# One full-width POOL add for q and k of a tile in place of two half-width adds, with the engines' orders planned anew

### What is the reference?

```python
# x: 4 sequences of 1024 tokens, 128 wide, fp32
def _layer(x, wqkv, qs, ksc, wo, lg, lb, w1, b1, w2, b2):      # 8 heads of 64, inner 512
    q, k, v = jnp.split(shift_token(x) @ wqkv, 3, axis=-1)      # then split into heads
    q, k = l2norm(q) * qs, l2norm(k) * ksc
    q = q * cos * scale + rotate_half(q) * sin * scale          # the rope
    k = k * cos / scale + rotate_half(k) * sin / scale
    x = x + local_attention(q, k, v) @ wo                       # windows of 64, looking back one
    h = layernorm(shift_token(x)) * lg + lb
    a, g = jnp.split(h @ w1 + b1, 2, axis=-1)
    return x + (a * gelu(g)) @ w2 + b2

ffn = lambda x: two _layers, one after the other
x = x + 0.5 * ffn(layernorm(x))
x = x + causal_attention(layernorm(x) @ W_qkv)                  # one head of 128, softmax over the past
x = x + 0.5 * ffn(layernorm(x))
```

### What was edited?

The two stages `add_q` and `add_k` of a tile, each a 128x512 add on POOL that waits for its own products, become one stage `rope_sum`, a 128x1024 add that waits for the products of q and of k. The next tile's products of q and of k both wait for that one add. In the planner the costs of a dozen stages and the biases are other numbers, so that the lists of all engines and the banks come out differently.

```diff
         source += [("i_norm", *INPUT[n - 2]) if n >= 2 else None]
-        add("i_stats", s, g, "DVE", 1040, source, age)
+        add("i_stats", s, g, "DVE", 1300, source, age)
         add("i_rstd", s, g, "POOL", 1400, [("i_stats", s, g)], age)
...
                                        lane("q", lane2), lane("k", lane2), lane("v", lane2)], age, ["xT"])
-        add("hi", s, m, "ACT", 370, [("xT", s, m)], age)
-        add("lo", s, m, "DVE", 480, [("hi", s, m)], age)
+        add("hi", s, m, "ACT", 590, [("xT", s, m)], age)
+        add("lo", s, m, "DVE", 640, [("hi", s, m)], age)
         add("q", s, m, "PE", 705, [("lo", s, m), of("tk", two), of("tq", two), of("sums", two)], age, ["q"])
...
         add("v_shift", s, m, "SP", 150, [("v_out", s, m), lane("mix", lane2)], age)
-        add("rope_q", s, m, "DVE", 1200, [("sq_q", s, m), of("add_q", one)], age)
-        add("rope_k", s, m, "DVE", 1200, [("sq_k", s, m), of("add_k", one)], age)
-        add("add_q", s, m, "POOL", 1300, [("rope_q", s, m)], age)
-        add("add_k", s, m, "POOL", 1300, [("rope_k", s, m)], age)
+        add("rope_q", s, m, "DVE", 1200, [("sq_q", s, m), of("rope_sum", one)], age)
+        add("rope_k", s, m, "DVE", 1200, [("sq_k", s, m), of("rope_sum", one)], age)
+        add("rope_sum", s, m, "POOL", 2280, [("rope_q", s, m), ("rope_k", s, m)], age)
         add("sums", s, m, "DVE", 1240, [("sq_k", s, m)], age)
...
         add("inv_out", s, m, "ACT", 110, [("inv", s, m), ("rope_k", s, m)], age)
-        add("roped", s, m, "DVE", 1160, [("inv_out", s, m), ("add_q", s, m), ("add_k", s, m)], age)
+        add("roped", s, m, "DVE", 1160, [("inv_out", s, m), ("rope_sum", s, m)], age)
         add("tq", s, m, "PE", 440, [("roped", s, m), of("scores", two)], age, ["tq"])
...
         add("kT", s, m, "ACT", 490 if m % K_SLOTS < K_SLOTS - 1 else 770, [("tk", s, m)], age)
-        add("scores", s, m, "PE", 1250, [("qT", s, m), ("kT", s, m), ring_p], age, ["s0", "s1"])
+        add("scores", s, m, "PE", 1260, [("qT", s, m), ("kT", s, m), ring_p], age, ["s0", "s1"])
         add("max0", s, m, "DVE", 640, [("scores", s, m), of("exp1", two)], age)
...
         add("pT1", s, m, "ACT", 490, [("tp1", s, m), ("pT0", s, m)], age)
-        add("mix", s, m, "PE", 1350, [("pT1", s, m), ("v_shift", s, m), of("wo", two)], age, ["oT"])
-        add("oT", s, m, OT_ENGINE, 600, [("mix", s, m)], age)
-        add("wo", s, m, "PE", 910, [("oT", s, m)], age, ["y"])
+        add("mix", s, m, "PE", 1130, [("pT1", s, m), ("v_shift", s, m), of("wo", two)], age, ["oT"])
+        add("oT", s, m, OT_ENGINE, 490, [("mix", s, m)], age)
+        add("wo", s, m, "PE", 895, [("oT", s, m)], age, ["y"])
         add("attend", s, m, "DVE", 220, [("wo", s, m)], age)
...
         add("ff_shift", s, f, "SP", 300, [("attend", s, m + i) for i in range(GROUP)] + [over], age)
-        add("ff_stats", s, f, "DVE", 1040, [("ff_shift", s, f), ("ff_norm", *FF[n - 2]) if n >= 2 else None], age)
+        add("ff_stats", s, f, "DVE", 1300, [("ff_shift", s, f), ("ff_norm", *FF[n - 2]) if n >= 2 else None], age)
         add("ff_rstd", s, f, "POOL", 1400, [("ff_stats", s, f)], age)
...
             add(f"gelu{c}", s, f, "ACT", 590, [(f"up{c}", s, f), free, turns["gelu"]], age, table="gelu")
-            add(f"hid{c}", s, f, "DVE", 680, [(f"gelu{c}", s, f), turns["hid"]], age)
+            add(f"hid{c}", s, f, "DVE", 665, [(f"gelu{c}", s, f), turns["hid"]], age)
         add("down", s, f, "PE", 2700, [(f"hid{N_CHUNKS - 1}", s, f)], age, ["ff"])
...
         used = ("g_v", *G_GROUPS[n - 1]) if n else None
-        add("g_stats", s, g, "DVE", 1040, [("pass_out", s, f), ("g_norm", *G_GROUPS[n - 2]) if n >= 2 else None], age)
+        add("g_stats", s, g, "DVE", 1300, [("pass_out", s, f), ("g_norm", *G_GROUPS[n - 2]) if n >= 2 else None], age)
         add("g_rstd", s, g, "POOL", 1400, [("g_stats", s, g)], age)
...
 OT_ENGINE = "ACT"
-TURN_TABLE = 3
-BIAS = {"add_k": 1.5, "add_q": 2.5, "attend": -3.75, "down": 3.5, "exp0": 1.5, "exp1": 0.5, "ffT": -1.5,
...
-LOCKED = ("i_norm", "ff_norm", "g_norm", "pass_out", "add_q", "add_k", "scale")
+TURN_TABLE = 3.5
+BIAS = {"attend": -2.25, "down": 2.5, "exp0": 1.5, "exp1": 0.25, "ff_add": -0.25, "ff_norm": -4.25, "ff_rstd": 1,
...
+LOCKED = ("i_norm", "ff_norm", "g_norm", "pass_out", "rope_sum", "scale")
 DRAINED_BY = {"xT": "lo", "q": "rope_q", "k": "roped", "v": "v_out", "tq": "qT", "tk": "kT", "s0": "exp0", "s1": "exp1",
...
         products_k = sem("products_k")
-        added_q = sem("added_q")
-        added_k = sem("added_k")
+        added = sem("added")
         summed = sem("summed")
...
                     if k:
-                        dve.wait_ge((added_q, added_k)[j], k)
+                        dve.wait_ge(added, k)
                     b = bank("qk"[j], s, m)
...
                 if stage == "roped":
-                    dve.wait_ge(added_q, k + 1)
-                    dve.wait_ge(added_k, k + 1)
+                    dve.wait_ge(added, k + 1)
                     dve.wait_ge(inv_in_bank, k + 1)
...
                 k = NO.get(("local", s, m))
-                if stage in ("add_q", "add_k"):
-                    j = ("add_q", "add_k").index(stage)
-                    pool.wait_ge((products_q, products_k)[j], k + 1)
-                    cols = slice(j * INNER, (j + 1) * INNER)
-                    pool.tensor_tensor(rope_a[:, k % RING, cols], rope_a[:, k % RING, cols], rope_b[:, cols],
-                                       ALU.add).then_inc((added_q, added_k)[j], 1)
+                if stage == "rope_sum":
+                    pool.wait_ge(products_q, k + 1)
+                    pool.wait_ge(products_k, k + 1)
+                    pool.tensor_tensor(rope_a[:, k % RING, :], rope_a[:, k % RING, :], rope_b[:, :], ALU.add).then_inc(added, 1)
                 if stage == "inv":
...
```

More of the change, by code:

```diff
@@ L360 @@
-LOCKED = ("i_norm", "ff_norm", "g_norm", "pass_out", "add_q", "add_k", "scale")
+TURN_TABLE = 3.5
+BIAS = {"attend": -2.25, "down": 2.5, "exp0": 1.5, "exp1": 0.25, "ff_add": -0.25, "ff_norm": -4.25, "ff_rstd": 1,
+        "ff_stats": 0.25, "g_T": -1, "g_add": -2.5, "g_exp": -2.75, "g_k": -4.5, "g_k_out": 6, "g_max": -1,
+        "g_mix": -0.5, "g_nT": -3.5, "g_norm": 2.25, "g_pT": 3.25, "g_q": -5.25, "g_q_out": -1.75, "g_rstd": -1.25,
+        "g_scores": 4.25, "g_stats": 0.25, "g_tp": 4.5, "g_v": 4.75, "g_v_out": -4.25, "gelu0": 3.5, "gelu1": 3.75,
+        "gelu2": 0.75, "hi": -0.75, "hid0": 2.5, "hid1": 1.5, "hid2": 3, "i_norm": 2, "i_rstd": -6, "i_stats": 6,
+        "inv": 5.5, "inv_out": -4.5, "inv_sum": -3.75, "k": 4, "kT": 2.25, "lo": -0.75, "load_x": -3.25,
+        "load_y": 3.25, "max0": 2, "max1": 3.5, "mix": 1.5, "nT": 1.75, "nT_lo": 1, "oT": 0.25, "pT0": 2.25,
+        "pT1": -3.75, "pass_out": 0.25, "q": 3.25, "qT": 0.5, "rope_k": 0.5, "rope_sum": -2, "roped": -3, "scale": 1,
+        "scores": -1.75, "sq_k": -1, "sq_q": -3.25, "store": -3.5, "sums": -0.5, "tk": -0.75, "tp0": 1.25,
+        "tp1": 3.5, "tq": -1.25, "up0": 0.75, "up1": -0.75, "up2": 1, "v": 4.25, "v_out": 0.75, "v_shift": 2.75,
+        "wo": -3.5, "xT": -3.5}
```

### What does the profiler show before the change?

One profiled execution on the slowest core, in us unless ns is written; L12 is line 12 of the kernel. 1 busy time (PEld: TensorE's weight loads), 2 busy tenths in 40 slices (PEclk: granted clock), 3 DMA queues, 4 the chain that ended last, 5 costly groups with the idle time before them and its releaser, 6 DMA issues.

```text
span 1531.4 us, 41083 instructions
## 1 busy us (share of the span) xinstructions
PE 1369.2 (89%) x15240; PEld 1119.7 (73%) x15240; DVE 1249.3 (82%) x2664; ACT 1227.3 (80%) x3896; POOL 1043.3 (68%) x768
## 2 busy tenths in 40 slices
PE   2798899999999999899989898999989999998985
PEld 2587777777877777777777776877777777777864
DVE  5887888879887988789778788978997888878682
ACT  2789888877887788788877888887778878998873
POOL 2887688846654777687766778765667558868471
PEclk9999999999999999999999999999999999999998
DMA  5111101101010101112111121100111111111111
GB/s 186 29 36 26 43 22 29 33 22 25 23 30 22 35 22 36 49 30 56 37 29 39 26 57 29 36 19 22 29 25 29 22 29 29 40 32 26 36 29 28
DMA packets 68594, 53.78 MB, mean 35 GB/s; under 512 B 39216, under 2 KB 51888, under 8 KB 68400
## 3 DMA queue, kind: packets, MB, share of 16 engines
q1 hardware_dynamic: 67536, 50.05, 13.7%
q10 hardware_dynamic: 864, 1.12, 0.2%
HBM read 9.20 MB, written 2.10 MB: 7 GB/s over the span
## 4 chain that ended last, share of the span: by engine, by line
PE 31%; DVE 26%; ACT 20%; POOL 9%; issue 6%; SPq 4%; DMA 4%; POOLq 0%; DVEq 0%; ACTq 0%
ACT probs L875 7%; PE bank L763 4%; POOL inv_norm L1146 3%; DMA shifted<-y 3%; DVE norm L1024 3%; DVE rope_a L1032 3%; PE bank L687 3%; DVE rope_a L1017 3%; DVE rope_b L1019 3%; PE bank L737 3%; PE bank L728 2%; POOL rope_a L1138 2%; PE bank L706 2%; DVE neg_max L1038 2%; ACT pT L882 2%
## 5 line engine op out<-in xcount | busy, mean ns | idle before, releaser
L875 ACT ACTIVATE probs<-bank,neg_max 128x128 f32<-128x128 f32 x1024 | 365.8, 387 | 40.2 <-DVE neg_max L1038 38.5
L1138 POOL TENSOR_TENSOR rope_a<-rope_a,rope_b 128x512 f32<-128x512 f32 x256 | 326.0, 1280 | 100.9 <-DVE rope_b L1019 100.8
L1146 POOL TENSOR_TENSOR inv_norm<-norm,minus_half 128x16 f32<-128x16 f32 x128 | 375.6, 2935 | 10.7
L1152 POOL TENSOR_TENSOR probs<-probs,inv_sum 128x1024 f32<-128x1024 f32 x128 | 243.8, 1905 | 178.4 <-DVE inv_sum L1044 178.3
L875 ACT ACTIVATION_READ_ACCUMULATOR probs<-bank,neg_max 128x1 f32 x1024 | 231.5, 226 | 0.0
L1017 DVE TENSOR_TENSOR rope_a<-bank,cos_t 128x512 f32<-128x512 f32 x256 | 174.1, 680 | 29.7 <-ACT squares L845 28.6
L679 PE MATMUL bank<-wqkv_lo,hT_hi 128*128 128x512 f32 x384 | 182.4, 475 | 13.2 <-DVE rope_b L1019 4.1
L1038 DVE TENSOR_REDUCE neg_max<-bank 128x4 f32<-128x512 f32 x256 | 169.8, 681 | 15.6 <-PE bank L706 14.2
L687 PE MATMUL bank<-ident,rope_a 128*128 128x128 f32 x1024 | 149.8, 283 | 28.2 <-DVE rope_a L1032 26.3
L1032 DVE TENSOR_TENSOR rope_a<-rope_a,bank 128x1024 f32<-128x1024 f32 x128 | 154.9, 1210 | 24.6 <-POOL rope_a L1138 13.2
L1019 DVE TENSOR_TENSOR rope_b<-bank,sin_t 128x512 f32<-128x512 f32 x256 | 174.2, 680 | 0.0
(11 more groups left out here) (123 smaller groups left out, 2958.9 us busy)
## 6 DMA issues: line engine op xcount, KB each, us to landing
v_even<-v_odd SPq DMA_DIRECT2D x240, 128.0 KB, 2.3
shifted<-y SPq DMA_DIRECT2D x32, 128.0 KB
shifted<-y SPq DMA_DIRECT2D x32, 112.0 KB
y<-in_x SPq DMA_DIRECT2D x8, 256.0 KB, 5.8
x<-in_x SPq DMA_DIRECT2D x8, 256.0 KB, 5.4
out_x<-x SPq DMA_DIRECT2D x8, 256.0 KB, 3.1
probs<-in_wqkv SPq DMA_DIRECT2D x1, 768.0 KB, 6.5
pT<-in_wqkv SPq DMA_DIRECT2D x1, 768.0 KB, 8.1
```

The costliest lines, as they stand in the source:

```text
L875: ins = act.activation(probs[:, shared_slot("local", s, m), i, :], b[:, c * P:(c + 1) * P], ACT.Exp, bias=neg_max[:, k % RING, i:i + 1], s ...
L1138: pool.tensor_tensor(rope_a[:, k % RING, cols], rope_a[:, k % RING, cols], rope_b[:, cols], ALU.add).then_inc((added_q, added_k)[j], 1)
L1146: pool.tensor_tensor(inv_norm[:, k % RING, :], norm2[:, k % RING, :], minus_half[:, :], ALU.pow).then_inc(inv_norm_ready, 1)
L1152: pool.tensor_tensor(probs[:, slot, :, :], probs[:, slot, :, :], inv, ALU.mult).then_inc(probs_ready, 1)
```

### How long did it take before?

| | before |
|---|---|
| median of three runs | 1535.06 us (1532.64 to 1536.25) |
| the profiled execution's own time | 1533.16 us |
| its span | 1531.4 us |
| DVE busy | 1249.3 us (82%) |
| ACT busy | 1227.3 us (80%) |
| mean granted TensorE clock | 0.978 |

### Did it help?

The edit cost 0.64% of the run time.

The kernel after took 1544.79 us (median of 5 runs, 1541.47 to 1547.18), beside 1535.06 us for the kernel before on the same chip (5 runs, 1531.35 to 1537.96). The ratio is 1.0064, with a 95% interval of 1.0041 to 1.0088: slower by 9.7 us. The profiled execution has a span of 1545.4 us.

A forecast was written before the change was run, and what follows sets the result against it. The prediction took PE to set the pace, busy 1369 of 1531 us. From 1535 us it summed -6 (direct gain), +8 (q add no longer under the k products) and -8 (new order) to 1529 us, range 1507 to 1553.

The forecast's parts named there:

- PE sets the pace: On PE, busy 1369 of 1531 us: a better order can win only from its 162 us of idle time.
- The wide add takes 1.9 to 2.5 us: On POOL, one 128x1024 add replaces two of 1280 ns: 0.1 to 0.6 us less per tile, 10 to 80 us in all.
- The q add can't run under the k products: On POOL, the sum finishes about 2.3 us after the last product instead of 1.28, delaying the scaling by the norms: +8 us.
- The new order wins 8 us: All engines' new lists: POOL with more slack delivers inv and scale earlier, 3 to 15 us of PE's idle time, 8 taken.
- The direct gain of 6 us: On POOL, the shorter add work, little of it on the path, was put directly at -6 us.
- The strongest way to the other side: Late sum holds back the next tile's products, new order misses PE's turns: 0.15 us in 128 tiles, 19 us, giving 1548 us.

### Why was the prediction wrong?

The main cause of the 9.7 us is two things of about equal size, the new order of the engines' lists and the length of the wide add on POOL (one of 128x1024 in place of two of 128x512). With the lists of after and two half adds in place of the wide one the kernel took 1537.55 us, 0.31% over before (interval 0.18 to 0.44%); that is the price of the new lists. The other half comes with the wide add, and the runs show it acting through DVE. At the last tile of each sequence DVE writes one column of zeros from two SBUF operands, and such an operation, when it met one of POOL's adds or its scaling of probs under way, ended only when that instruction did. Those 16 operations took 393 ns on average before and 1350 ns after, one of them 2.33 us, begun 0.05 us behind the start of the sum and ended with it. With one operand of theirs taken from PSUM, and nothing else of after changed, they took 154 ns, PE's own waits for that line of the kernel fell from 14.6 to 6.6 us, and the kernel took 1535.33 us, ratio 1.0012 (0.9999 to 1.0025) against 1.0064 (1.0041 to 1.0088).

Point by point:

- **"PE sets the pace", and only its idle time can be won.** PE was busy 1365.5 us after, beside 1369.2, and the loss is in its idle part, which grew from 162 to 180 us. That the busy part stays as it is did not hold for every order: with other lists for the kernel before it was 1385.2 us, at a mean granted clock of 0.967 in place of 0.978.
- **The wide add takes 1.9 to 2.5 us, and saves 10 to 80 us of POOL time.** It took 2375 ns, and POOL's busy time fell by 20 us, while the kernel became slower.
- **The q add can't run under the k products, +8 us.** This was mis-sized. Two half adds that both wait for both products took 1538.67 us, and free ones 1537.55 us, ratios of 1.0033 and 1.0031, each known to about 2 us: nothing that can be measured. With the new lists POOL mostly comes to the add when both products are there; in the kernel after it waited for them 28 times in 128 tiles.
- **The new order wins 8 us.** This is the step that failed, and with it the direction. The lists cost 0.31%, 4.8 us. The reason given, more slack on POOL and better costs for the statistics, was no evidence for a gain: lists of the kernel before that came from a penalty for changing ACT's table of 3.25 in place of 3 took 1566.25 us, 32 us more. Other lists can cost anything of that size, and those of before were good ones. Which of their thousands of places costs the 4.8 us was not found. Three things are seen and were not tested: a longer wait of POOL for the sums of squares (127.4 us, 54.9 before); two more loads of ACT's table, 1.28 us each; and PE's waits for the line with the zero column, 6.6 us with the new lists even where it took 154 ns, 0.3 us before.
- **The direct gain of 6 us.** It wasn't there. Between the half adds that wait for both products and the wide add the ratio goes from 1.0033 to 1.0064, about 5 us the other way. The step left out is what a longer instruction on POOL does to DVE beside it, and the kernel before already showed it: the group with the zero column had 393 ns where the same 64x1 operation on PSUM had 154.
- **The strongest way to the other side**, that the late sum holds back the next tile's products, did not happen in the kernel after: no first product waits for POOL in its trace. So it is luck that 1548 us, the time given for it, comes near the measured one, and that the range up to 1553 us held it. It is real on the lists of before. There the kernel with the wide add, put at the place of the later of the two adds, took 1716.81 us, and DVE waited 176.1 us for POOL's sum ahead of the next products. In that form the wide add needs new lists, and their price belongs to the change.

The Trainium skill has this on its page "SBUF — State Buffer", section "Who interferes with whom": a DVE instruction with two SBUF inputs contends with a GpSimd instruction that reads SBUF, one with at most one SBUF input, outside the 2-port modes, doesn't, and the port pair that the two engines share is an exclusive lock. This case agrees for the adds and the scaling of probs: 12 operations with two SBUF operands ended within 30 ns of the POOL instruction ahead of them, and the 38 with one took 154 ns on average, 156 ns at most. It doesn't agree for the inverse norms, which read SBUF too and take 2.93 us: six of the operations with two SBUF operands, five before and one after, fell into one and took 149 to 152 ns. Here the measurement decides: what counts is which instruction POOL runs, and not only for how long.

What stays open: the half adds with that operand in PSUM were not run, nor was the kernel before with it. Two half adds already had 548 ns in those operations, so some of the 8 us that the operand in PSUM gave back might be won there, and in the kernel before, as well, and the price of the lists may hold some of it. From the half adds that wait for both products (1.0033) to the wide add (1.0064) only the length of the instructions differs, and that step of 0.3%, about 5 us, is the cleaner figure for the width, though the two intervals (1.0019 to 1.0046 and 1.0041 to 1.0088) overlap a little. That these 5 us are all due to the 16 operations is likely, not shown: between the free half adds and the wide one they grew by 12.8 us of DVE time, the column sums of the causal attention by 2.8 us and the normalisations by 1.7 us. Nor is it known why the kernel with the sum cut to 64 columns, at 1524.66 us, is a further 11 us faster than the one with the PSUM operand; shorter column sums (177 ns, from 620), shorter normalisations (389 ns, from 449) and an earlier scaling all fit.

### What carries over to other kernels?

Before two instructions on POOL are merged into a longer one, look through DVE's groups for operations whose operands all lie in SBUF, and compare their mean with that of the same shape on PSUM: the difference is what they already stand behind POOL. See in the timeline which POOL instructions they end with; behind those the standing grew here with the instruction's length. Taking one operand from PSUM can be worth more than the merge. And when a change brings a new order of everything with it, run the change on the old order and the old work on the new one before giving either a share of the result.

### What did the runs show of the hardware?

- A DVE operation on 64 single elements with two SBUF operands took 2.33 us behind a 128x1024 add on POOL, and 0.15 us with one operand in PSUM, beside the same add.
- The same operation took 0.15 us in the middle of POOL's inverse norms (128x16 elements to the power -0.5, 2.93 us, operands in SBUF). In the kernel before, 42 normalisations on DVE began with at least 0.15 us of the inverse norms still to run and took 341 ns on average; 21 began so under a half add and took 1191 ns.
- On POOL a 128x1024 fp32 add took 2375 ns and two 128x512 ones 2 x 1280 ns, so one instruction less saves 185 ns; the 128x1024 multiplication of probs by inv_sum, one value per head broadcast over its 128 columns, took 1897 ns, a fifth less than the add of the same size.
- The same work in another order took 1566.25 instead of 1533.88 us, with four more loads of ACT's table and a mean granted TensorE clock of 0.967 in place of 0.978.
